# Two-layer sequence model on eight cores: a different inverse root and no shift in every norm

### Which function is being tuned?

```python
def _layernorm(x, axis=-1, eps=1e-05):
    m = jnp.mean(x, axis=axis, keepdims=True)
    v = jnp.var(x, axis=axis, keepdims=True)
    return (x - m) / jnp.sqrt(v + eps)
...
# layer 0, first half: state-space scan, gated, RMS norm, out projection, layer norm (ln_g, ln_b)
x = _layernorm(x + _L0_attn_ref(x, ...))
# layer 0, second half: latent attention (RMS norm, layer norm of the 64-wide latent), experts (RMS norm)
x = _layernorm(x + _L0_ffn_ref(x, ...))
# layer 1: flow attention, then a ternary MLP with a layer norm on its 512-wide hidden row
x = _layernorm(x + _L1_attn_ref(x, ...))
x = _layernorm(x + _L1_ffn_ref(x, ...))
```

### What was edited?

The inverse root takes one third-order step and one second-order step in place of three second-order steps. The norms keep the mean (formed beside the variance) and write (x - mean) * root, where they wrote x * root + shift; only one shift, `both_b`, is left, and it is formed without a wait behind it. The lists of woven places are shortened by the yields that are gone.

```diff
     yield from link.lazy(eng.tensor_scalar(y.bitcast(I32), v.bitcast(I32), -0.5, MAGIC, ALU.mult, ALU.add))
     yield from link.lazy(eng.tensor_tensor(h, v, y, ALU.mult))
-    for k in range(3):
-        yield from link.lazy(eng.scalar_tensor_tensor(out=t, in0=h, scalar=-0.5, in1=y, op0=ALU.mult, op1=ALU.mult))
-        if k < 2:
-            eng.scalar_tensor_tensor(out=h, in0=t, scalar=1.5, in1=h, op0=ALU.add, op1=ALU.mult)
-        yield from link.lazy(eng.scalar_tensor_tensor(out=y, in0=t, scalar=1.5, in1=y, op0=ALU.add, op1=ALU.mult))
+    yield from link.lazy(eng.tensor_tensor(t, h, y, ALU.mult))
+    yield from link.lazy(eng.scalar_tensor_tensor(out=t, in0=t, scalar=-10.0 / 3.0, in1=t, op0=ALU.add, op1=ALU.mult))
+    eng.scalar_tensor_tensor(out=h, in0=t, scalar=5.0, in1=h, op0=ALU.add, op1=ALU.mult)
+    yield from link.lazy(eng.scalar_tensor_tensor(out=y, in0=t, scalar=5.0, in1=y, op0=ALU.add, op1=ALU.mult))
+    yield from link.lazy(eng.scalar_tensor_tensor(out=t, in0=h, scalar=-0.5 * THIRD_ORDER ** 3, in1=y,
+                                                  op0=ALU.mult, op1=ALU.mult))
+    yield from link.lazy(eng.scalar_tensor_tensor(out=y, in0=t, scalar=1.5 * THIRD_ORDER, in1=y, op0=ALU.add, op1=ALU.mult))
...
     yield from link.lazy(last)
+    eng.tensor_scalar(s.mean[:, :], s.sum[:, :], 0.5, None, ALU.mult)
     yield from link.lazy(eng.scalar_tensor_tensor(out=s.dif[:, :], in0=s.dif[:, :], scalar=0.25, in1=s.dif[:, :],
                                   op0=ALU.mult, op1=ALU.mult))
...
     yield from inverse_root(eng, link, s.v[:, :], s.y[:, :], s.t[:, :], s.h[:, :])
-    yield from link.lazy(eng.scalar_tensor_tensor(out=s.b[:, :], in0=s.sum[:, :], scalar=-0.5, in1=s.y[:, :],
-                                  op0=ALU.mult, op1=ALU.mult))
...
                     yield from norm_scales(nc.vector, link, s, EPS_LN, DM)
-                    yield from link.lazy(nc.vector.tensor_scalar(nmean[:, own], s.sum[:, :], -0.5, None, ALU.mult))
...
-                    yield from link.lazy(nc.vector.scalar_tensor_tensor(
-                        out=both_b[:, i, :, :], in0=s.sum[:, :].unsqueeze(1).to_broadcast([P, 2, G]), scalar=-0.5,
-                        in1=both_y[:, i, :, :], op0=ALU.mult, op1=ALU.mult))
+                    nc.vector.scalar_tensor_tensor(out=both_b[:, i, :], in0=s.mean[:, :], scalar=-1.0,
+                                                   in1=both_y[:, i, 0, :], op0=ALU.mult, op1=ALU.mult)
                     after(dve, xnT_done, i)
                     for t, k in enumerate(tiles):
-                        last = nc.vector.tensor_scalar(xn[:, t, :], h[:, k, :], both_y[:, i, 1, t:t + 1],
-                                                       both_b[:, i, 1, t:t + 1], ALU.mult, ALU.add)
+                        last = nc.vector.tensor_scalar(xn[:, t, :], h[:, k, :], s.mean[:, t:t + 1],
+                                                       both_y[:, i, 1, t:t + 1], ALU.subtract, ALU.mult)
...
-DVE_SETUP0 = [k for k, n in ((1, 5), (2, 5), (3, 5), (4, 5), (5, 5), (6, 5), (7, 6), (8, 6), (15, 14)) for _ in range(n)]
-DVE_LEAVE1 = [k for k in range(28, 42)]
-DVE_SETUP1 = [0, 0, 0, 0, 0, 1, 1, 1, 1, 2, 2, 2, 2, 2]
+DVE_SETUP0 = [k for k, n in ((1, 4), (2, 4), (3, 4), (4, 4), (5, 4), (6, 5), (7, 5), (8, 5), (15, 12)) for _ in range(n)]
+DVE_LEAVE1 = [k for k in range(24, 35)]
+DVE_SETUP1 = [0, 0, 0, 0, 1, 1, 1, 1, 2, 2, 2, 2]
...
-DVE_EXPERTS1 = [k for k, n in ((2, 3), (3, 3), (4, 3), (5, 3), (7, 6), (10, 1)) for _ in range(n)]
+DVE_EXPERTS1 = [k for k, n in ((2, 3), (3, 3), (4, 3), (5, 2), (7, 6), (10, 1)) for _ in range(n)]
...
-DVE_FLOW0 = [k for k, n in ((0, 4), (1, 4), (2, 4), (3, 2), (6, 1), (8, 1)) for _ in range(n)]
+DVE_FLOW0 = [k for k, n in ((0, 4), (1, 4), (2, 4), (6, 1), (8, 1)) for _ in range(n)]
```

More of the change, by code:

```diff
@@ L59 @@
 MAGIC = 1597463007.0
+THIRD_ORDER = 3.0 / 8.0
 BF16_ONES = 1.0019378662109375
@@ L126, in __init__ @@
         self.h = sb(name + "_h", [P, n], F32)
-        self.b = sb(name + "_shift", [P, n], F32)
+        self.mean = sb(name + "_mean", [P, n], F32)
 def norm_moments(eng, link, s, eps, widths, v):
@@ L255, in program @@
         rh = sb("rh", [P, TILES])
-        nmean = sb("nmean", [P, TILES])
         ns = [NormScratch(sb, f"mnorm{i}") for i in range(STEPS)]
@@ L262, in program @@
         both_h = sb("both_h", [P, STEPS, 2, G])
-        both_b = sb("both_b", [P, STEPS, 2, G])
+        both_b = sb("both_b", [P, STEPS, G])
         latent, masks = Constants(sb, signals, "latent", d), Constants(sb, signals, "latent_bf16", d)
@@ L874, in setup @@
                         k = i * G + t
-                        last = nc.scalar.activation(x_all[:, k, :], h[:, k, :], ACT.Identity, bias=both_b[:, i, 0, t:t + 1],
+                        last = nc.scalar.activation(x_all[:, k, :], h[:, k, :], ACT.Identity, bias=both_b[:, i, t:t + 1],
                                                     scale=both_y[:, i, 0, t:t + 1])
@@ L1114, in leave @@
                     yield from norm_scales(nc.vector, link, s, EPS_LN, DM)
-                    yield from link.lazy(nc.vector.tensor_scalar(nmean[:, own], s.sum[:, :], -0.5, None, ALU.mult))
                     dve.wait_ge(xb_ready, 1)
                     for t, k in enumerate(tiles):
-                        last = nc.vector.scalar_tensor_tensor(out=h[:, k, :], in0=h[:, k, :], scalar=nmean[:, k:k + 1],
-                                                              in1=ln_g[:, :], op0=ALU.add, op1=ALU.mult)
+                        last = nc.vector.scalar_tensor_tensor(out=h[:, k, :], in0=h[:, k, :], scalar=s.mean[:, t:t + 1],
+                                                              in1=ln_g[:, :], op0=ALU.subtract, op1=ALU.mult)
                     yield from link.lazy(last)
@@ L1127, in leave @@
                     yield from link.lazy(last)
[L1128 to L1134, removed]
+                    yield from norm_moments(nc.vector, link, s, 0.0, DM, s.v[:, :])
+                    nc.vector.tensor_scalar(both_v[:, i, 1, :], s.v[:, :], 1.0 + EPS_RMS2, EPS_RMS2 * EPS_LN,
+                                            ALU.mult, ALU.add)
+                    yield from link.lazy(nc.vector.tensor_scalar(both_v[:, i, 0, :], s.v[:, :], EPS_LN, None, ALU.add))
                     yield from inverse_root(nc.vector, link, both_v[:, i, :, :], both_y[:, i, :, :], both_t[:, i, :, :],
                                             both_h[:, i, :, :])
-                    yield from link.lazy(nc.vector.scalar_tensor_tensor(
-                        out=both_b[:, i, :, :], in0=s.sum[:, :].unsqueeze(1).to_broadcast([P, 2, G]), scalar=-0.5,
-                        in1=both_y[:, i, :, :], op0=ALU.mult, op1=ALU.mult))
+                    nc.vector.scalar_tensor_tensor(out=both_b[:, i, :], in0=s.mean[:, :], scalar=-1.0,
+                                                   in1=both_y[:, i, 0, :], op0=ALU.mult, op1=ALU.mult)
                     after(dve, xnT_done, i)
                     for t, k in enumerate(tiles):
-                        last = nc.vector.tensor_scalar(xn[:, t, :], h[:, k, :], both_y[:, i, 1, t:t + 1],
-                                                       both_b[:, i, 1, t:t + 1], ALU.mult, ALU.add)
+                        last = nc.vector.tensor_scalar(xn[:, t, :], h[:, k, :], s.mean[:, t:t + 1],
+                                                       both_y[:, i, 1, t:t + 1], ALU.subtract, ALU.mult)
                     last.then_inc(xn_ready, 1)
@@ L1159, in norm @@
                         for t in range(G):
-                            last = nc.vector.tensor_scalar(lat[:, t, :], latp[i][:, t, :], s.y[:, t:t + 1],
-                                                           s.b[:, t:t + 1], ALU.mult, ALU.add)
+                            last = nc.vector.tensor_scalar(lat[:, t, :], latp[i][:, t, :], s.mean[:, t:t + 1],
+                                                           s.y[:, t:t + 1], ALU.subtract, ALU.mult)
                         last.then_inc(lat_ready, 1)
@@ L1626, in vector_norm @@
         for t in range(G):
-            last = nc.vector.tensor_scalar(self.x_all[:, s * G + t, :], acc[:, t, :], ns.y[:, t:t + 1], ns.b[:, t:t + 1],
-                                           ALU.mult, ALU.add)
+            last = nc.vector.tensor_scalar(self.x_all[:, s * G + t, :], acc[:, t, :], ns.mean[:, t:t + 1],
+                                           ns.y[:, t:t + 1], ALU.subtract, ALU.mult)
         last.then_inc(self.x_ready, 1)
@@ L2019, in vector @@
         for t in range(G):
-            nc.vector.tensor_scalar(self.own_x[:, t, :], self.projected(t), ns.y[:, t:t + 1], ns.b[:, t:t + 1],
-                                    ALU.mult, ALU.add).then_inc(sems["x_ready"], 1)
+            nc.vector.tensor_scalar(self.own_x[:, t, :], self.projected(t), ns.mean[:, t:t + 1], ns.y[:, t:t + 1],
+                                    ALU.subtract, ALU.mult).then_inc(sems["x_ready"], 1)
 class TernaryMlp:
@@ L2114, in vector @@
```

(4 more changed lines are left out.)

### What did one profiled run look like?

One profiled execution on the slowest core, in us unless ns is written; L12 is line 12 of the kernel. 1 busy time (PEld: TensorE's weight loads), 2 busy tenths in 40 slices (PEclk: granted clock), 3 DMA queues, 4 the chain that ended last, 5 costly groups with the idle time before them and its releaser, 6 DMA issues.

```text
span 415.8 us, 5915 instructions; the slowest of 8 cores (410.9 to 415.8 us)
## 1 busy us (share of the span) xinstructions
PE 355.7 (86%) x2215; PEld 207.1 (50%) x2215; DVE 263.8 (63%) x762; ACT 165.0 (40%) x331; POOL 44.5 (11%) x35
## 2 busy tenths in 40 slices
PE   0879788559887388999999989989999999999993
PEld 0235455336643144444334324423587678779962
DVE  0298949974883957799999951424464643642376
ACT  1487650114001245555554558858312242050050
POOL 8426142024100202000000000000000000000000
PEclk9969999885888689999999999969999999995698
DMA  7910000015650344400000000000000000000000
GB/s 183 319 60 0 2 1 2 0 52 155 180 172 2 116 112 133 99 1 3 1 2 2 1 2 0 2 1 2 2 0 2 0 0 2 0 2 0 2 0 26
DMA packets 12075, 17.01 MB, mean 41 GB/s; under 512 B 1040, under 2 KB 10896, under 8 KB 11664
## 3 DMA queue, kind: packets, MB, share of 16 engines
q1 hardware_dynamic: 11904, 16.17, 13.4%
q10 hardware_dynamic: 144, 0.48, 0.4%
HBM read 11.60 MB, written 4.98 MB: 40 GB/s over the span
## 4 chain that ended last, share of the span: by engine, by line
PE 67%; DVE 19%; DMA 4%; issue 4%; ACT 3%; POOL 1%; SPq 0%; DVEq 0%; ACTq 0%
DVE neg L1188 11%; PE front_psum L680 7%; PE front_psum L1503 7%; PE front_psum L1512 7%; PE front_psum L704 6%; PE front_psum L626 5%; PE front_psum L458 4%; PE front_psum L464 3%; DMA mamba_in_constants<-in_mamba_in 2%; PE front_psum L471 2%; PE front_psum L595 1%; ACT shared L899 1%; PE front_psum L527 1%; PE front_psum L1810 1%; DMA kst<-k_parts 1%
## 5 line engine op out<-in xcount | busy, mean ns | idle before, releaser
L899 ACT ACTIVATE shared<-front_psum 128x512 f32<-128x512 f32 (+3 forms) x192 | 81.7, 496 | 66.4 <-PE front_psum L708 47.8
L1188 DVE TENSOR_REDUCE neg<-front_psum 128x1 f32<-128x512 f32 (+3 forms) x152 | 92.3, 654 | 19.7 <-PE front_psum L629 17.0
L680 PE MATMUL front_psum<-shared,vst 128*32 128x512 f32 (+3 forms) x384 | 42.0, 510 | 0.0
L626 PE MATMUL front_psum<-kst,late_queries 128*128 128x512 bf16 (+3 forms) x128 | 37.7, 343 | 1.2 <-DVE neg L1188 0.6
L704 PE MATMUL front_psum<-late_queries,kst 128*128 128x512 bf16 (+3 forms) x128 | 34.9, 356 | 0.9
L1503 PEld LDWEIGHTS front_psum<-moe_late_constants,qst 128*128 128x128 f32 x256 | 29.4, 192 | 2.9 <-issue 2.7
L1503 PE MATMUL front_psum<-moe_late_constants,qst 128*128 128x128 f32 x256 | 29.8, 275 | 0.0
L1512 PE MATMUL front_psum<-ta,moe_constants 128*128 128x512 f32 x64 | 29.8, 595 | 0.0
L626 PE MATMUL front_psum<-kst,qst 128*128 128x128 bf16 (+3 forms) x64 | 18.9, 339 | 10.8 <-DVE neg L1188 8.4
L458 PE MATMUL front_psum<-latent_bf_constants 128*128 128x384 bf16 x135 | 26.3, 338 | 0.0
L708 PE MATMUL front_psum<-latent_bf_constants 128*128 128x128 bf16 x128 | 25.9, 222 | 0.0
(11 more groups left out here) (362 smaller groups left out, 576.3 us busy)
## 6 DMA issues: line engine op xcount, KB each, us to landing
q_parts<-xbc SPq DMA_DIRECT2D x6, 384.0 KB, 2.6
k_parts<-xbc SPq DMA_DIRECT2D x6, 384.0 KB, 3.5
kst<-k_parts SPq DMA_DIRECT2D x4, 432.0 KB
latent_constants<-in_latent SPq DMA_DIRECT2D x1, 1377.5 KB, 13.5
moe_constants<-in_moe SPq DMA_DIRECT2D x1, 1358.5 KB, 17.4
moe_late_constants<-in_moe_late SPq DMA_DIRECT2D x1, 1024.0 KB, 11.3
qst<-q_parts SPq DMA_DIRECT2D x2, 432.0 KB
late_queries<-q_parts SPq DMA_DIRECT2D x2, 432.0 KB
```

What stands on the lines that cost most here:

```text
L626: last = nc.tensor.matmul(out, qst[hf][:, e, pair, t * P:(t + 1) * P], kst[:, e, pair, part * 512:part * 512 + width], start=True, stop=no ...
L680: last = nc.tensor.matmul(ps[32 * c:32 * c + 32, ACC, q0:512], vst[:, j, 4 * g + c, :], pt[:, u % 2, c, q0:512], start=(j == 0), stop=(m = ...
L899: nc.scalar.activation(pt[:, u % 2, c, q0:512], ps[:, bank, q0:512], ACT.Exp, scale=float(AD) ** -0.5).then_inc(exp_done, 1)
L1188: nc.vector.tensor_reduce(neg[:, n % 2, part, at:at + (heads - 1) * G + 1:G], ps[:, max_uses[u][0], 0:heads * width].rearrange("p (c w) -> ...
```

### What were the times without the change?

| what | value |
|---|---|
| time, median of 3 runs | 417.61 us (416.87 to 418.83) |
| time of the profiled execution | 417.67 us |
| its span, slowest core (all cores) | 415.8 us (410.9 to 415.8) |
| TensorE busy | 355.7 us, 86% |
| VectorE busy | 263.8 us, 63%, 762 instructions |
| ScalarE busy | 165.0 us, 40% |
| chain that ended last, by engine | PE 67%, DVE 19%, DMA 4%, issue 4%, ACT 3% |
| root of the ternary hidden norm | last operation starts at 406.88 us, takes 0.16 us |
| second product of the ternary layer (L2072), in the chain of waits | 404.96 us, for 3.59 us |

### Did it help?

Change in run time: -0.93%.

| | before | after |
|---|---|---|
| median time | 417.94 us | 413.92 us |
| ratio of the times, 95% interval | 1 | 0.9907 [0.9881, 0.9933], so 3.9 us less |
| instructions on VectorE, and its busy time on the page's core | 762, 263.8 us | 733, 260.2 us |
| cores that kept a mean granted clock of 0.90 or more: median span | 412.2 us (68 spans) | 410.4 us (62 spans) |
| of these, spans of 414 us or more | 13 | none; the longest is 412.1 us |

The 68 spans of before come from its profiled execution and the 14 beside the experiments, the 62 of after from the first 8 executions of the changed kernel. Two of these 8 executions hold one core each at 0.891 and took 421.8 and 421.9 us; the other six took 413.1 to 414.0 us, with no core above 412.1. Six more executions of the changed kernel, beside the experiments, gave 19 cores of 0.90 or more: median 410.8 us, one of them at 415.5 us.

A forecast was written before the change was run, and what follows sets the result against it. It took chains of linked small VectorE steps to set the time where exposed; last norm 0.4, expert norm 0.4, latent norms 0.8, scan 0.6 and second exit 0.1 sum to 2.3 us of 417.6, predicting 415.5 us, range 413.8 to 417.2.

The forecast's parts named there:

- The price of a step: Small VectorE steps: linked 0.19 to 0.20 us, unlinked 0.07 to 0.08; a full norm's change saves about 0.4 us.
- The flow norm behind 27 unchanged fillers: Before the ternary layer, 27 filler matmuls run 4.39 us up to 399.05 us, number unchanged: counted as nothing.
- the ternary norm behind matmuls: The ternary norm is hidden by matmuls that end at 408.55 us: counted as nothing.
- The scan, 0.6 us: Second scan, VectorE nearly full and carrying the first state-space exit: seven operations fewer are worth 0.6 us.
- the first latent norm, 0.4 us: One of two latent norms on the chain through lat, together counted at 0.8 us.
- The second latent norm, 0.4 us: The other of two latent norms on the chain through lat, together counted at 0.8 us.
- The second exit of the scan, 0.1 us: Exit feeding xbc on the chain: 0.1 us only, as TensorE takes the maxima's turn before the transposes of xbc.
- The attention and the experts pass an earlier start on: The sum stands, less a little where the exponential and maximum stage absorbs an earlier start; no size given.
- The strongest way to the other side: Woven stretches: new counts delay first maxima's turn and second latent set-up, about 1.5 us each, giving 418.5 us; slower 0.07.

### Why was the prediction right in its direction and its range, and 1.6 us short?

The kernel became 3.9 us faster (ratio 0.9907 [0.9881, 0.9933]); 2.1 to 2.3 us were forecast. The main cause of what was measured is in two parts. Shorter VectorE work in three exposed places gives a typical core 1.7 us: 0.9 in the scan with the first latent norm, 0.4 in the last expert norm, 0.4 in the last norm. The rest, about 2 us, is that the metric takes the slowest of eight cores, and cores that fall behind by more time at half clock became rare. Of the spans on cores that kept a mean granted clock of 0.90 or more, 13 of 68 of before are 414 us or more, none of the first 62 of after, while the median span moved only from 412.2 to 410.4 us. They didn't disappear: two of the first eight executions of the changed kernel had one core at 419.8 and 420.0 us, with a mean clock of 0.891, and took 421.8 and 421.9 us. The first part is shown by changing the norms in two halves. The second is located in the traces, and why the change brings it is not shown.

The measured 413.9 us lies 0.1 us inside the lower end of the forecast range of 413.8 to 417.2 us. That it lies inside is luck in part, as about half of the gain came from a source that the prediction doesn't name.

- **The price of a step** (0.20 us linked, 0.08 unlinked, a full norm shorter by about 0.4 us): right. The last norm and store fell from 7.24 to 6.85 us, the last expert norm's stretch from 5.99 to 5.60 us, and with the late norms changed alone both fell as far. The Trainium skill, in "VectorE: DVE Perf Modes", section "The DRAIN you can't avoid", says of a row of copies that the semaphore after each costs nothing extra. In this trace it does on small operations: a link costs 0.12 us on a 128x4 one, and for these the measurement decides.
- **The flow norm behind 27 unchanged fillers and the ternary norm behind matmuls: nothing.** Right: 13.54 us from the statistics of the flow norm to the last ternary product, in both kernels and on the cores that weren't at half clock there.
- **The scan, 0.6 us, and the first latent norm, 0.4 us**: right together, 38.6 to 37.7 us at the middle. With the early norms changed alone it was 37.3 to 38.0, with the late ones alone 38.6.
- **The second latent norm, 0.4 us**: too much. From its statistics to its result it took 8.5 us before and 8.4 after, as it is woven with rotations and maxima; the stretch from the first latent norm to the second turn of maxima kept its 61.7 us within 0.7 on the seven comparable cores of after (61.1 to 62.4).
- **The second exit of the scan, 0.1 us**, because TensorE takes the turn of the maxima ahead of the transposes: right for a typical core. The exit's result came 30.4 us after the latent norm and now comes at 29.1 us, but the turn behind it stayed at 30.9 and 30.8 us.
- **The attention and the experts pass an earlier start on**: right, 115.6 and 64.96 us in both.
- **The strongest way to the other side**, that the new counts delay the turns by 1.5 us in two places: it didn't come. The last maximum did move behind the exit's result, at no cost to the turn on a typical core.

The step that failed is the sum itself: "The sum is 0.4 + 0.4 + 0.8 + 0.6 + 0.1 = 2.3 us of 417.6". It added what a core's chain gives and took it off the time of the slowest core; the time at half clock, which tells a slow core from a typical one, was put at nothing. The profiled core 0 of before ended at 415.8 us where its neighbours ended at 411 to 412, and the 3.65 us between it and the median were 0.7 at its start, 1.6 between the first latent norm and the second turn of maxima, and 1.3 in the last attention stage. The last two of these are the clock. Between the latent norm and the second turn of maxima this core waited 2.22 us for the stack of keys; behind the wait the granted clock fell to 0.50 for 3.4 us, and the stretch up to the second turn (the step in which VectorE takes over the attention's row maxima from TensorE) took 63.3 us where it took 61.7 or 61.8 on six cores. In the last attention stage, behind its wait for the ternary sums the granted clock fell to 0.50 (the lower level, 1.2 GHz) for 6.8 us on core 0, for 3.4 us on others, and the stage took 20.0, 18.7, or, on cores where the clock never fell, 18.0 us. After the change none of the seven cores at a mean clock of 0.90 or more had 6.8 us, but the eighth did, and took 36.9 us in the flow layer where before took 31.6: that one ended at 419.8 us. Nine filler matmuls at the wait for the ternary sums kept the clock full there on all 32 cores of four runs, and the stage took 17.98 us on each.

Had the clock in the last attention stage been the whole reason, the kernel before would have lost its stragglers with the fillers. It didn't: they still ended at 415.0 to 415.7 us, since they were 1.6 us behind before the attention, and got 1.6 us at the half clock back in the flow layer (33.15 instead of 31.5 us). The typical core of the changed kernel pays there too: four of seven had 33.2 us in the flow layer and 18.0 in the last attention stage, the other three 31.6 and 18.7. So what decides the slowest core of before is mostly the 63.3 us pattern ahead of the attention, and in all profiles that pattern goes with the clock: the seven cores that took 63.0 us or more, all with the old early norms, had 16.6 to 17.1 us at half clock between the first matmul on the keys and the second turn of maxima, the other 36 comparable cores, old norms or new, 13.7 us. With the new early norms the half clock ahead of the keys lasted 20.5 us on 23 of 23 cores, with the old ones 17.1 us or less on 18 of 20. With 20.5 us TensorE's fixed work ahead of the keys ended about 2 us later, so that it waited 0.9 us at most where it had waited up to 2.5, and no more half clock followed; one core with the old norms had the 20.5 us and keys as late as any, and took 62.3 us. So neither fewer operations nor the last maximum's new place behind the exit's result is needed to escape the pattern. Why the new norms bring the longer half clock ahead of the keys is open. The whole times of the partial kernels are of no use here, so the split rests on stretches of single cores, and the median span of the kernel with the early norms alone, 413.1 us, didn't follow its stretches: 0.7 us of it is a store that ended later, and in its profile three of four cores had 33.2 or 36.9 us in the flow layer.

The Trainium skill, in "TensorE: Matmul & The Clock Gate", section "What's actually happening", calls the gate's window free-running, which doesn't reset when a kernel starts. The traces agree as far as they go: behind the same wait of 1.40 us the cores of before got 3.4 or 6.8 us at half clock, and those of after 0, 3.4 or 6.8 us.

### What carries over to other kernels?

Price a shortened chain of small VectorE steps by its links, place by place, and count it only where no filler or matmul ends later. Then look at all cores, not only at the slowest: a change of the typical core and a change of the slowest one are two predictions, and the gap between them (here 3.65 us of 415.8) can move by as much as the work. Judge cores by a clock that their own waits don't lower: two cores of the changed kernel fell out of the comparison at a mean clock of 0.891, and they were its slowest. And fillers at one wait can move the half clock on to the next: they did on the three slowest cores of before, and not on seven others; in the changed kernel all ten cores with fillers had the long flow layer, where three of seven without them hadn't.

### What did the runs show of the hardware?

- The time at half clock behind a wait came in three sizes, 0, 3.4 and 6.8 us in the last attention stage, at the same pattern of TensorE's waits (1.40 us ahead of the ternary sums), and cost 0, 0.7 and 2.0 us. In the flow layer a rarer pattern cost more: two comparable cores, one of after with fillers, one with the early norms alone, took 36.9 us there instead of 31.6, and so did the slowest core of after (30.7 us at half clock on end).
- Some 128x4 operations on VectorE, six of the 762 or 733, take 0.87 to 1.13 us instead of 0.16, the same ones in the order of instructions on every comparable core. In the first latent norm of after, core 0 (timeline), it is the fifth step of the root. Before, it was the sixth step of the root, with 1.00 us. What holds them is open.

```profile
90.00 1.07 DVE L111 SCALAR_TENSOR_TENSOR latnorm_h<-latnorm_t,latnorm_h 128x4 f32<-128x4 f32 x1
```
